# Second sorted list of a graph network: VectorE adds both z rows of a tile, GpSimd only gathers them

### What does this kernel compute?

```
in_deg  = min(segment_sum(1, dst), 511);  out_deg = min(segment_sum(1, src), 511)
sum3d   = segment_sum(edge_attr @ W_sum + b_sum, src)
out     = xn + z_in[in_deg] + z_out[out_deg] + cent_term + vor_term + sum3d
```

### What does the change do?

GpSimd keeps `gather_z` and loses `add_z`: its queue is now the gathers of tiles 0 to 49, one after the other, each from tile 6 on behind the wait for `z_added`. VectorE's `add_z_out(t)` takes over the wait for the two transfers of tile t and the add of the `z_in` row, raises `z_in_added` itself, waits for that, and then adds the `z_out` row as before. The places where `add_z_out` is called, the six places of `z_rows` and all else stay.

```
--- before.py
+++ after.py
@@ -1136,17 +1136,8 @@
                                             bass.IndirectOffsetOnAxis(ap=z_idx[:, 2 * t + k:2 * t + k + 1].bitcast(U32), axis=0)
                                             ).then_inc(z_rows_in[u], 16)
 
-            def add_z(t):
-                u = t % ZU
-                pool.wait_ge(z_rows_in[u], 32 * (t // ZU + 1))
-                pool.tensor_tensor(Rt(t), Rt(t), z_rows[0:P, 2 * u * D:(2 * u + 1) * D], ALU.add).then_inc(z_in_added, 1)
-
-            for t in range(ZU - 1):
+            for t in range(NT):
                 gather_z(t)
-            for t in range(NT):
-                if t + ZU - 1 < NT:
-                    gather_z(t + ZU - 1)
-                add_z(t)
 
         @block.vector
         def _(dve):
@@ -1163,6 +1154,8 @@
             def add_z_out(t):
 
                 u = t % ZU
+                dve.wait_ge(z_rows_in[u], 32 * (t // ZU + 1))
+                dve.tensor_tensor(Rt(t), Rt(t), z_rows[0:P, 2 * u * D:(2 * u + 1) * D], ALU.add).then_inc(z_in_added, 1)
                 dve.wait_ge(z_in_added, t + 1)
                 dve.tensor_tensor(Rt(t), Rt(t), z_rows[0:P, (2 * u + 1) * D:(2 * u + 2) * D], ALU.add).then_inc(z_added, 1)
```

### Where does the old version spend its time?

The page is one execution under the profiler, slowest core; times in us unless marked ns, Lnnn a source line. Parts: engine busy times, 40 slices in busy tenths (PEclk is TensorE's granted clock), DMA queues, the critical chain, the costliest instruction groups (busy, mean ns, idle before and its releaser), DMA issues. The chain is left out here.

```text
span 5827.4 us, 55903 instructions
## 1 busy us (share of the span) xinstructions
PE 3771.0 (65%) x15976; PEld 2734.7 (47%) x15976; DVE 3398.3 (58%) x6459; ACT 749.7 (13%) x1759; POOL 3633.3 (62%) x3833
## 2 busy tenths in 40 slices
PE   0006666479319914789967777776666666546995
PEld 0002222236219914668844444444444444336884
DVE  8989999864618814662445665654333333376223
ACT  8300000143100000032310000000000000022331
POOL 1777777777876676601157777777777777501552
PEclk9999999999659967999987788778877888667997
DMA  4333333333349946600043333333333333621225
GB/s 113 99 100 101 107 102 102 107 100 102 90 150 378 379 143 203 213 18 1 17 119 104 105 105 104 104 104 106 106 106 106 106 106 106 74 88 44 72 72 171
DMA packets 594577, 675.30 MB, mean 116 GB/s; under 512 B 215966, under 2 KB 449496, under 8 KB 594034
## 3 DMA queue, kind: packets, MB, share of 16 engines
q0 software_dynamic: 145440, 364.03, 21.7%
q1 hardware_dynamic: 346606, 200.47, 12.7%
q10 hardware_dynamic: 102244, 107.43, 5.4%
HBM read 531.94 MB, written 139.66 MB: 115 GB/s over the span
## 5 line engine op out<-in xcount | busy, mean ns | idle before, releaser
L1711 POOL DMA_INDIRECT rows<-projected_rows,pw_in x1664 | 1592.3, 957 | 576.7 <-issue 487.4
L1960 PE MATMUL pg<-rows,hot 128*125 128x256 f32 x3328 | 1171.3, 489 | 641.4 <-DVE hot L1800 361.9
L635 POOL DMA_INDIRECT rows_by_src_a<-ring,pos_src x1216 | 1210.6, 996 | 353.5 <-issue 336.9
L1960 PEld LDWEIGHTS pg<-rows,hot 128*125 128x125 f32 x3328 | 722.1, 236 | 1063.1 <-DVE hot L1800 531.4
L1726 DVE TENSOR_TENSOR agg<-agg,pg 125x256 f32 x832 | 349.3, 420 | 1056.2 <-PE pg L1960 1047.7
L986 PE MATMUL pqkv<-hots 128*126 128x450 bf16 x1042 | 458.3, 595 | 205.9 <-DVE hots L664 205.9
L1081 PE MATMUL pqkv<-hots,XT 128*128 128x125 f32 x3024 | 341.1, 276 | 219.7 <-DVE hots L880 219.6
L1081 PEld LDWEIGHTS pqkv<-hots,XT 128*128 128x128 f32 x3024 | 340.4, 193 | 220.6 <-DVE hots L880 220.4
L635 POOL DMA_INDIRECT rows_by_src_b<-ring,pos_src x347 | 354.4, 1021 | 101.0 <-issue 96.0
L986 PEld LDWEIGHTS pqkv<-hots 128*126 128x126 bf16 x1042 | 193.5, 216 | 471.5 <-DVE hots L664 395.4
L1800 DVE SCALAR_TENSOR_TENSOR hot<-pw_in,m_block_first,g_numbers 128x250 f32<-128x250 int32 x832 | 391.1, 470 | 38.6 <-DMA m_wn<-in_L_gnn_W_r 15.4
(11 more groups left out here) (442 smaller groups left out, 6170.6 us busy)
## 6 DMA issues: line engine op xcount, KB each, us to landing
ring<-in_edge_attr SPq DMA_DIRECT2D x142, 704.0 KB
XT<-rows_by_src_a ACTq DMA_DIRECT2D x252, 387.0 KB, 6.6
win<-rows_by_src_b SPq DMA_DIRECT2D x112, 387.0 KB, 4.1
rows<-projected_rows,pw_in POOLq DMA_INDIRECT x1664, 2.7
rows_by_src_a<-ring,pos_src POOLq DMA_INDIRECT x1216
XT<-moe_results SPq DMA_DIRECT2D x25, 448.0 KB
e_w<-in_L_ffn_W SPq DMA_DIRECT2D x16, 512.0 KB
pw_in<-pairs_by_dst SPq DMA_DIRECT2D x432, 2.0 KB
```

The source lines that it names most:

```text
L635: pool.indirect_dma_start(rows_a_d if c < CA else rows_b_d, bass.IndirectOffsetOnAxis(ap=pos_src[:, c:c + 1].bitcast(U32), axis=0), ring4[ ...
L1711: pool.indirect_dma_start(rows[:, (2 * (s % RU) + r) * D:(2 * (s % RU) + r + 1) * D], None, proj_d, bass.IndirectOffsetOnAxis(ap=pairs_of( ...
L1960: mm = pe.matmul(pg[0:P, s % 4, 0:D], hot[:, ((s % 4) * 2 + r) * P:((s % 4) * 2 + r + 1) * P], rows[:, (2 * (s % RU) + r) * D:(2 * (s % RU ...
```

### What were the times without the change?

| what | value |
|---|---|
| runs of the kernel before | 5824.57, 5827.73, 5833.26 us; median 5827.73 |
| span of the profiled execution | 5827.4 us |
| granted TensorE clock, mean over the span | 0.861 of 2.4 GHz |
| the 50 z adds of VectorE (L1167), first to last start | 2257.7 to 2458.1 us |
| the stage, first gather to first instruction behind the barrier | 2236.8 to 2499.5 us |

### Did it help?

The kernel now needs 0.8% less time.

The changed kernel takes 5783.68 us (median of four runs) beside 5830.49 us for the kernel before; the ratio is 0.992, 95% interval 0.9908 to 0.9932. Predicted were 5774 us and a gain of 53.4 us; the medians differ by 46.8 us, the profiled executions by 48.4 (spans 5827.4 and 5779.0 us). The interval stands for a gain of 40 to 54 us.

The account below looks back on a forecast made before the run. Bound taken: a chain through GpSimd's queue and VectorE, 4.22 us a turn. 49 turns of 3.02 make 148.0 instead of 200.4, gaining 52.4, plus 1 at the end: 5827.7 - 53.4 = 5774.3 us; own range 5767 to 5784, stated up to 5801.

Parts of the forecast that it names:

- VectorE's 3.02 us: VectorE's turn after the change: 2.54 us without waits, 0.42 for the new add, 0.03 and 0.03 for waits.
- just keeping up: GpSimd's two gathers a turn after the change: 2.50 us if short, 3.54 if long, taken as fitting into 3.02.
- GpSimd as the bound: Rival 1: every gather meets a two-input operation and takes 1.47; turn 3.54, gain 26.9, 5800.8 us; chance 0.14.
- The transfers as the bound at 310 GB/s: Rival 2: full transfer rate is only 310 GB/s; turn 3.40, gain 33.7, 5794.0 us; chance 0.10.
- Rivals 3 and 4: VectorE stands for both gathers, turn 5.52, 5897.8 us; or for one, turn 4.27, 5836.5 us; chance 0.04 each.
- The rule that I weighed: Skill page's inference that `tensor_tensor` doesn't delay descriptor making: gathers 0.95 us, GpSimd 2.50 a turn; the prediction's rows disagreed.
- So the order of GpSimd's queue makes a chain: GpSimd's gather for tile t+5 waits for VectorE's add of t-1 before adding tile t: turn 4.22 us, VectorE waiting 1.58.
- I take 1 us of the 1.4: Stretch's end, last `hot` to last accumulate: 3.81 us before, 2.4 if TensorE weren't behind; 1 us of gain taken.
- TensorE's idle time is for `hot`: A sign that would show the forecast right, in TensorE's waits after the change.
- gathers have idle time in front, for `z_added`: A sign that would show the forecast right, in GpSimd's gathers after the change.
- 61 gathers took 1.051 on average: Evidence from list A for gather cost beside `hot`: with 0.30 each, 2.70 us a turn for two; used against rival 1.
- The transfers' 2.82 us a turn: Two windows and two gathers a turn, 1.055 MB at 374 or 378 GB/s; said to hide under 3.02 with little to spare.

Follow-up runs that it names:

- one_add: The changed kernel without VectorE's add of the z_out row, gathers of both tables kept: 5765.82 us, ratio 0.9888.
- iota_psum_after: The changed kernel with the row numbers that `hot` compares with copied once to PSUM and read there: 5780.63 us, ratio 0.9919.
- third_on_pool: The changed kernel with `hot` reading row numbers from PSUM and every third tile's z_in add back on GpSimd, gathering four tiles ahead: 5779.69 us, ratio 0.9916.
- look_3_iota_psum: The kernel before with GpSimd gathering 3 tiles ahead instead of 5, and `hot` reading its row numbers from PSUM: 5782.03 us, ratio 0.992.
- look_3: The kernel before with GpSimd gathering 3 tiles ahead instead of 5, still adding the z_in rows: 5818.98 us, ratio 0.9982.
- after_again: The changed kernel run again with no edit: 5777.83 us, ratio 0.9915.
- gather_accumulates: GpSimd's indirect DMAs add the z rows to R themselves, all z_in then all z_out, with no z add on any engine: 5939.52 us, ratio 1.0192.
- the padding: The changed kernel with 50 small memsets on GpSimd behind its gathers: 5781.05 us, ratio 0.9919.

### Why was the prediction right, and where not?

**The turn.** VectorE's 3.02 us became 3.01: the z_in add takes 0.42, the second follows 0.03 to 0.04 us behind its end, and no wait of either shows. 49 x 3.02 = 148.0 became 147.5. one_add shows that VectorE's work is what sets it, and iota_psum_after that GpSimd does not.

**What hides.** TensorE (96.7 us busy of 100 now), the transfers (348 GB/s; 1.055 MB in 3.02 us are 349) and the landing (three places would do) hide, as argued. GpSimd "just keeping up" held, with two gathers in each turn: 0.30 + 1.45 + 0.30 + 0.95 is 3.00 us beside VectorE's 3.01. The first gets through at a `hot`'s end, as described. The second comes earlier than I had it: it starts 0.03 us behind the second `hot` and ahead of the z adds (2264.84), and is not delayed at all.

**The rivals.** GpSimd as the bound didn't come true: the long gather is 1.44 in the median for the z_in rows, but the other stays at 0.95. The exclusive lock of the Trainium skill's page "SBUF — State Buffer", section "SBUF: two separate sides", agrees with what a gather does that meets a `hot`: it ends 0.83 us behind the `hot`'s end. It doesn't agree with third_on_pool, where the add that started first was lengthened as well. And it doesn't follow that all gathers meet a `hot`. The transfers as the bound at 310 GB/s fell with the 348 of the changed kernel, and with the 386 of one_add; the share of 0.81 at 251 GB/s was largely waiting. Rivals 3 and 4 need VectorE to stand while a gather comes through; it doesn't, and two gathers come through in every turn.

**The rule that I weighed.** On the Trainium skill's page "SBUF — State Buffer", section "Who interferes with whom", the rule that two SBUF inputs contend with a GpSimd instruction that reads SBUF agrees with these runs, if a gather counts as one for its row numbers: with the second input in PSUM the gather takes 0.95. The inference there that `tensor_tensor` doesn't delay the making of descriptors disagrees with these gathers: inside a z add, a `tensor_tensor`, one takes 1.13 in look_3_iota_psum.

**What the prediction had wrong.**
- "So the order of GpSimd's queue makes a chain": true as a description, but read as the cause it says too much. With the order alone loosened (look_3) the turn falls by 0.16 us of 1.21. GpSimd's two gathers and its add, lengthened by VectorE's operations, filled 4.06 us by themselves. The change gains because it takes the add from GpSimd, not only because it unties the queue; the sum came out as both go at once.
- "I take 1 us of the 1.4" at the end of the stretch. From the start of the last `hot` to the last accumulate it is now

```profile
2406.17 0.99 DVE L1168 SCALAR_TENSOR_TENSOR hot<-win,win_base,iota_f 128x750 f32<-128x750 f32 x1
...
2409.80 0.28 DVE L1152 TENSOR_TENSOR XT<-XT,pw 128x125 f32 x1 [1.05 <-PE pw L1209]
```

  3.63 us, where it was 3.81: 0.2 us. The last three windows have no z tile behind them, so their `hot` come at 1.10 us again, and TensorE at 1.34 falls behind once more.
- That the stage's 53.8 us lie so near 53.4 is in part luck. The turns gave 52.9 us, 0.5 more than summed; the end gave 0.3 instead of 1; and 0.6 came between the first gather and the first z_out add, where I had put no change, for which I have no cause.
- Two of the signs. One, "TensorE's idle time is for `hot`": TensorE hardly shows idle time; it is busy 96.7 us with 799 records, where 895 fit into 100 us. The other, "gathers have idle time in front, for `z_added`": they have 0.30, which is no wait.
- "61 gathers took 1.051 on average": these 61 are stores of rows from SBUF into `rows_by_src_b`, not gathers, so they were no row for a gather's cost. That two gathers fit into a turn is shown by the changed kernel itself.
- The transfers' 2.82 us a turn: at 386 GB/s, as in one_add, it is 2.73. They hide either way.
- The 0.3 us around the span and the same rest of the program. The stage gave 53.8 us where 53.4 were forecast, the medians only 47 to 52 (46.8 here, at the edge of the forecast's own 5767 to 5784; 51.6 in after_again against its own runs of before). What follows the stage took 3325.8 to 3331.6 us in the five profiles with the z_in add on GpSimd and 3327.1 to 3335.0 in the eight with all or most of it on VectorE (both without gather_accumulates). A few microseconds, 0.1%, may be lost later; neither the profiles nor the runs can tell that from their own spread, the padding explained nothing, and it stays open.

No run was clearly faster than the changed kernel with the same result. look_3_iota_psum comes near it from the other side: with the order loosened and `hot` out of the gathers' way, the old split takes 3.30 us a turn and 5.6 us more in the stage, which the medians don't tell apart.

### What carries over to other kernels?

When two engines wait for each other in turn, breaking the order of the queue is worth only the distance to the next engine's own work; add up each engine's turn with the durations it has under the other's load before calling the order the cause. Move work to the engine whose turn, with it, is still below the old one, and check every other engine and the transfers against the new turn. A gather on GpSimd beside VectorE operations with two SBUF operands should be costed at its long duration, or one of the operands put in PSUM.

### What did the runs show of the hardware that I had not expected?

- A `hot` with one operand in PSUM takes the same 0.99 us as with both in SBUF, and doesn't delay a gather (0.95 or 0.96 instead of 1.47).
- An accumulating indirect DMA holds GpSimd 2.0 us for 125 rows, twice a plain one for 128, and beside full transfers GpSimd stood up to 34.5 us before the next.
- The transfers moved 386 GB/s at a busy share of 1.03 (one_add, 2260 to 2370 us), where the earlier trace rows has at most 378.
- A GpSimd add and VectorE adds with two SBUF operands lengthen each other, also the one that started first: 0.73 to 0.99, 0.42 to 0.77 and 0.83.
